# The front's last three stores issued in the attention block, and the first gate diagonals formed in the front

### Which function is being tuned?

```python
x = x + attn_a(layernorm(x))      # 16 heads of 16, gated relative-position bias
x = x + ffn_int8(layernorm(x))
x = x + attn_b(layernorm(x))      # causal, 4 key heads
x = x + ffn_int8(layernorm(x))
# attn_a:
q, k, v = (split_heads(h @ W.T + b) for W, b in ((Wq, bq), (Wk, bk), (Wv, bv)))
gates = sigmoid((split_heads(h) @ gru_W.T + gru_b).reshape(B, H, N, 2, 4).sum(-1))
gate_out = gates[..., 0:1] * (gates[..., 1:2] * gru_const - 1.0) + 2.0
scores = q @ k.T / 4 + gate_out * rel_embed[buckets]      # N = 1024
out = softmax(scores) @ v
out = out @ Wo.T + bo
```

### Which lines change?

The front no longer issues its last three stores (the last key parts, and the second sequence's gates in two forms); SyncE issues them first in the attention block. The halved identity and the first group's eight diagonals are formed by GpSimd in the front, after the first sequence's gates and key differences. They and the front's `parts` now lie in the memory of the attention's probabilities, so the first group's diagonals no longer lie in `item`, and GpSimd writes the second group's there without waiting for the first group's maxima.

```diff
+            probabilities = first.enter_context(nc.sbuf_tensor("probabilities", [P, 2, G, N], F32))
+            ident_half = first.enter_context(nc.sbuf_tensor("ident_half", [P, HALF], F32))
             qkv_left = front_a(nc, a, residual.start, ident, identb, eps, qw, rs, tabs, tabsb, skew, far_rows,
-                               gall, q1, k1, kd1, g1, gate1, v1, B, shared, tables_in, first_group, life)
+                               gall, q1, k1, kd1, g1, gate1, v1, B, shared, tables_in, first_group, life,
+                               probabilities, ident_half)
...
-        parts = sb("parts", [P, QK, 3, N], BF16)
-        dparts = sb("difference_parts", [P, KE, 2, N // 2], BF16)
+        spare = probabilities[:].rearrange("p b g n -> p (b g n)").bitcast(BF16)
+        parts = spare[:, 0:QK * 3 * N].rearrange("p (j s n) -> p j s n", j=QK, s=3)
+        first_diagonals = spare[:, QK * 3 * N:].rearrange("p (t g c) -> p t g c", t=NT, g=G)
...
+        def write_qk(sp, b, j):
+            dst = (q1, k1)[j // KE][b, :, (j % KE) * P:(j % KE + 1) * P, :]
+            sp.dma_start(dst.rearrange("s p n -> p s n"), parts[:, j]).then_inc(s_qk_out[j], 16)
+
+        def write_gates(sp, b):
+            sp.dma_start(g1[b].rearrange("s h n -> (s h) n"), gT[:]).then_inc(s_g_out, 16)
+            sp.dma_start(gate1[b], gate_rows[:].rearrange("h k n -> h (k n)")).then_inc(s_g_out, 16)
+
+        def store_last(sp):
+            write_qk(sp, B - 1, KE + 1)
+            write_gates(sp, B - 1)
...
-                store_qk(1, KE + 1)
-                store_gates(1)
...
+                def diagonals_of_first_group():
+
+                    pool.wait_ge(w_in, 16 * W_LOADS)
+                    pool.tensor_tensor(ident_half[:], ident[:, 0:HALF], ident[:, HALF:], ALU.add).then_inc(s_half, 1)
+                    pool.wait_ge(s_half, 1)
+                    wait_gates_stored(pool, 0)
+                    for t in range(NT):
+                        gate = gall[:, 0, :, t, 0:G].rearrange("p k g -> p g k").unsqueeze(3).to_broadcast([P, G, 2, HALF])
+                        pool.tensor_tensor(first_diagonals[:, t].rearrange("p g (k c) -> p g k c", k=2),
+                                           ident_half[:].unsqueeze(1).unsqueeze(1).to_broadcast([P, G, 2, HALF]), gate,
+                                           ALU.mult)
...
                 for b in range(B):
                     gate_steps(b)
                     for m in range(KE):
                         key_differences(b, m)
+                    if b == 0:
+                        diagonals_of_first_group()
...
-        prob = sb("prob", [P, 2, G, N], F32)
+        prob = sb("prob", [P, 2, G, N], F32) if causal else far[-2]
...
                 if not causal:
+                    pending.store_last(sp)
                     pending.wait_stored(sp, 0)
                 load(0, 1)
                 if not causal:
...
+                        elif not causal:
+                            pending.wait_parts_stored(sp, B - 1)
                         load(b2, h2)
...
-                    pool.tensor_tensor(ident_half[:], ident[:, 0:HALF], ident[:, HALF:], ALU.add).then_inc(s_blank, 1)
-                    pool.wait_ge(s_blank, 1)
-                    for t in range(NT):
-                        diagonals(0, 0, t)
-                    pool.wait_ge(s_dgb, NT)
                     for n in range(1, SETS):
                         pool.memset(KA[n][BLANK_ROW:BLANK_ROW + D], 0.0).then_inc(s_blank, 1)
-                        pool.wait_ge(s_blank, n + 1)
+                        pool.wait_ge(s_blank, n)
 
                     for t in range(NT):
-                        pool.wait_ge(s_max, MAX_0 + max_through[t])
                         diagonals(*following(0, 0), t)
...
+                    diagonal = (pending.first_diagonals if first_of_all else DGB)[row, i, g, :]
+                    row_tile(bank, c0 // 2, c1 // 2, rows, diagonal, moving, True)
...
-                    if u % G == 0:
-                        pe.wait_ge(s_dgb, NT * n + i + 1)
+                    if u % G == 0 and n > 0:
+                        pe.wait_ge(s_dgb, NT * (n - 1) + i + 1)
                     wait_past(pe, s_above, done_before(n, u))
-                    bias(pair_banks(n, u)[1], i, g, hg, 1)
+                    bias(pair_banks(n, u)[1], i, g, hg, 1, n == 0)
...
-                    pe.wait_ge(s_blank, SETS)
+                    pe.wait_ge(s_blank, SETS - 1)
...
```

More of the change, by code:

```diff
@@ L170, in build_kernel @@
                            first.enter_context(nc.sbuf_tensor("first_differences", [EVEN_ROW, G, N // 2], BF16)))
+            probabilities = first.enter_context(nc.sbuf_tensor("probabilities", [P, 2, G, N], F32))
+            ident_half = first.enter_context(nc.sbuf_tensor("ident_half", [P, HALF], F32))
             qkv_left = front_a(nc, a, residual.start, ident, identb, eps, qw, rs, tabs, tabsb, skew, far_rows,
-                               gall, q1, k1, kd1, g1, gate1, v1, B, shared, tables_in, first_group, life)
+                               gall, q1, k1, kd1, g1, gate1, v1, B, shared, tables_in, first_group, life,
+                               probabilities, ident_half)
             first_rest = attend(nc, "A", B, life, ident, identb, q1, k1, v1, o1, i1, shared, first_group, qkv_left,
                                 (a["wo"], a["bo"]),
-                                far=(kd1, g1, gate1, far_rows, gall, tabs, tabsb, tables_in),
+                                far=(kd1, g1, gate1, far_rows, gall, tabs, tabsb, tables_in, probabilities, ident_half),
                                 selectors=(a["isel"], a["mask"]), following_residual=(residual, a["x"]))
@@ L252, with __init__ @@
 class Front:
-    def __init__(self, load_table, wait_parts_stored, wait_gates_stored, wait_stored):
+    def __init__(self, load_table, wait_parts_stored, wait_gates_stored, wait_stored, store_last, first_diagonals):
         self.load_table, self.wait_parts_stored = load_table, wait_parts_stored
         self.wait_gates_stored, self.wait_stored = wait_gates_stored, wait_stored
+        self.store_last, self.first_diagonals = store_last, first_diagonals
 class Rest:
@@ L272, in front_a @@
 def front_a(nc, a, scratch, ident, identb, eps, qw, rs, tabs, tabsb, skew, far_rows, gall, q1, k1, kd1, g1, gate1, vt, B, shared,
-            tables_in, first_group, life):
+            tables_in, first_group, life, probabilities, ident_half):
     QK = 2 * KE
@@ L330, in front_a @@
         row_f32 = sb("row_f32", [H, RELW], F32)
+        dparts = sb("difference_parts", [P, KE, 2, N // 2], BF16)
         far = sb("far", [6 * H, 8], F32)
@@ L394, in front_a @@
         KD = 3
+        s_half = sem("half_identity")
         s_strip = sem("table_strips_stored")
@@ L486, in store_qk @@
                     sp.wait_ge(s_cut, QK * b + PLACE[j] + 1)
-                    dst = (q1, k1)[j // KE][b, :, (j % KE) * P:(j % KE + 1) * P, :]
-                    sp.dma_start(dst.rearrange("s p n -> p s n"), parts[:, j]).then_inc(s_qk_out[j], 16)
+                    write_qk(sp, b, j)
                 def store_differences(b, m):
@@ L496, in store_gates @@
                     sp.wait_ge(s_gT, b + 1)
-                    sp.dma_start(g1[b].rearrange("s h n -> (s h) n"), gT[:]).then_inc(s_g_out, 16)
-                    sp.dma_start(gate1[b], gate_rows[:].rearrange("h k n -> h (k n)")).then_inc(s_g_out, 16)
+                    write_gates(sp, b)
                 def swap_gates(b):
@@ L918, in _ @@
                     project_qk(b, 3)
-    return Front(load_table, wait_parts_stored, wait_gates_stored, wait_stored)
+    return Front(load_table, wait_parts_stored, wait_gates_stored, wait_stored, store_last, first_diagonals)
 def attend(nc, tag, B, life, ident, identb, q, k, values, o, inverse, shared, early, pending, next_weights, far=None,
@@ L964, in attend @@
         if not causal:
-            kd, g1, gate, far_rows, gall, tabs, tabsb, (bf16_tables_in, f32_tables_in) = far
+            kd, g1, gate, far_rows, gall, tabs, tabsb, (bf16_tables_in, f32_tables_in), _, ident_half = far
             table_landed = 16 * P // STRIP
@@ L969, in attend @@
             near = sb("near", [P, 2, NEAR], F32)
-            ident_half = sb("ident_half", [P, HALF], F32)
             DGB = shared.item[:].rearrange("p k n -> p (k n)").bitcast(BF16).rearrange("p (t g c) -> p t g c", t=NT, g=G)
@@ L984, in attend @@
         s_zero = None if causal else sem("difference_rows_cleared")
-        s_blank = None if causal else sem("half_identity_and_key_rows_cleared")
+        s_blank = None if causal else sem("key_rows_cleared")
         s_diff = None if causal else sem("odd_less_even_ready")
@@ L1633, in row_tile, with bias @@
                     return x
-                def bias(bank, i, g, hg, odd):
+                def bias(bank, i, g, hg, odd, first_of_all):
                     c0, c1 = max(0, P * i - BEFORE), min(N, P * (i + 1) + BEFORE)
@@ L1645, in bias @@
```

(11 more changed lines are left out.)

### Where does the old version spend its time?

One profiled execution on the slowest core, in us unless ns is written; L12 is line 12 of the kernel. 1 busy time (PEld: TensorE's weight loads), 2 busy tenths in 40 slices (PEclk: granted clock), 3 DMA queues, 4 the chain that ended last, 5 costly groups with the idle time before them and its releaser, 6 DMA issues. The chain is left out here.

```text
span 967.6 us, 22368 instructions; the slowest of 8 cores (959.3 to 967.6 us)
## 1 busy us (share of the span) xinstructions
PE 826.1 (85%) x8464; PEld 346.9 (36%) x8464; DVE 712.3 (74%) x1701; ACT 639.6 (66%) x817; POOL 465.4 (48%) x539
## 2 busy tenths in 40 slices
PE   3984799999999999999987573868999999998852
PEld 2552333333333333333224442323443344432441
DVE  4866978888888887888655967397887788871287
ACT  1446789999999999999883243424656666667411
POOL 8337868787878787876683100290111122122100
PEclk9977899999999999999998786767999999998875
DMA  7596792573836253630403304225116321302211
GB/s 168 83 265 193 127 171 56 106 136 91 155 86 113 77 86 91 89 90 15 135 16 107 121 1 109 61 41 126 34 27 159 56 47 17 53 14 63 61 44 44
DMA packets 70235, 85.52 MB, mean 88 GB/s; under 512 B 22626, under 2 KB 43026, under 8 KB 69903
## 3 DMA queue, kind: packets, MB, share of 16 engines
q1 hardware_dynamic: 65967, 80.40, 39.9%
q10 hardware_dynamic: 3664, 3.41, 1.3%
q0 software_dynamic: 496, 0.26, 0.1%
HBM read 60.69 MB, written 22.09 MB: 86 GB/s over the span
## 5 line engine op out<-in xcount | busy, mean ns | idle before, releaser
L1391 POOL TENSOR_TENSOR Anear<-Agates,tabs 128x484 f32<-128x484 f32 (+2 forms) x256 | 240.2, 942 | 84.0 <-DVE Asc L1557 79.8
L1464 ACT ACTIVATE Aprob<-Asc 128x1024 f32<-128x1024 f32 x256 | 261.1, 1020 | 8.3 <-DVE Asc L1557 7.1
L1557 DVE TENSOR_TENSOR Asc<-Asc,Anear 128x484 f32<-128x484 f32 (+2 forms) x256 | 156.3, 611 | 85.7 <-PE Asc L1622 84.7
L1464 ACT ACTIVATE Cprob<-Csc 128x1024 f32<-128x1024 f32 (+4 forms) x176 | 150.1, 871 | 80.8 <-PE Csc L1614 80.5
L1755 PE MATMUL Aop<-Aprob,values 128*17 128x256 f32 (+2 forms) x2048 | 158.2, 385 | 3.0 <-ACT Aprob L1464 1.3
L1495 DVE CUSTOM_DVE_ANT_0 Aabove<-Amp,Aabove 128x512 f32<-128x512 f32 x230 | 157.1, 683 | 2.4 <-PE Amp L1631 1.3
L1441 ACT ACTIVATE Aabove<-Amp 128x512 f32<-128x512 f32 x230 | 137.6, 598 | 25.5 <-PE Amp L1631 12.8
L1360 POOL TENSOR_SCALAR_AFFINE_SELECT Cprob<-Cprob 128x512 f32<-128x512 f32 x64 | 40.6, 635 | 201.5 <-ACT Cprob L1464 201.5
L1507 DVE TENSOR_REDUCE Cmx<-Cmp 128x1 f32<-128x512 f32 (+2 forms) x164 | 107.0, 685 | 26.4 <-PE Cmp L1709 12.9
L1622 PE MATMUL Asc<-AQA,AKA 115*128 115x512 bf16 (+9 forms) x440 | 97.5, 325 | 4.5 <-ACT Aprob L1464 4.5
L1755 PE MATMUL Cop<-Cprob,next_v 128*17 128x128 f32 (+1 forms) x1728 | 93.8, 315 | 1.4 <-POOL Cprob L1360 1.1
(11 more groups left out here) (287 smaller groups left out, 1232.7 us busy)
## 6 DMA issues: line engine op xcount, KB each, us to landing
Agates<-gate SPq DMA_DIRECT2D x16, 1024.0 KB, 6.3
AQA<-q SPq DMA_DIRECT2D x35, 128.0 KB
o<-group_out SPq DMA_DIRECT2D x64, 64.0 KB, 2.1
tabs<-skew SPq DMA_DIRECT2D x32, 121.0 KB, 5.2
AKA<-k SPq DMA_DIRECT2D x30, 128.0 KB
CQA<-q SPq DMA_DIRECT2D x30, 128.0 KB
q<-parts SPq DMA_DIRECT2D x4, 768.0 KB, 4.9
k<-parts SPq DMA_DIRECT2D x4, 768.0 KB, 5.9
```

The lines of the kernel that those rows point to most:

```text
L1391: pool.tensor_tensor(near[:, u % 2, 0:hi - lo], gates[:, g, lo:hi], tabs[:, hg * G + g, place], ALU.mult).then_inc(s_prod, 1)
L1464: act.activation(prob[:, j % 2, heads[0]:heads[-1] + 1, lo:], score_view(u, heads, lo), ACT.Exp).then_inc(s_exp, 1)
L1557: vec.tensor_tensor(sc[:, u % 2, lo:hi], sc[:, u % 2, lo:hi], near[:, u % 2, 0:hi - lo], ALU.add).then_inc(s_near, 1)
```

### How long did it take before?

| | |
|---|---|
| time, median of 3 runs | 983.83 us (973.57 to 989.18) |
| profiled execution | 969.33 us, span of its slowest core (core 5) 967.6 us |
| spans of the eight cores | 959.3 to 967.6 us |
| busy share of the span | PE 85%, DVE 74%, ACT 66%, POOL 48% |
| 75 to 90 us (front's end), core 5 | PE 5.78 of 15 us, DVE 10.86, granted PE clock 0.79 |
| 90 to 112 us (first group's maxima) | PE 16.62 of 22 us, DVE 19.01, granted PE clock 0.83 |
| 112 to 122 us (second group begins) | PE 4.94 of 10 us, DVE 7.82, granted PE clock 0.62 |

### Did it help?

Slower: a run takes 1.1% more time than it did.

| | before | changed |
|---|---|---|
| time, median (range) of 22 runs each | 980.27 us (968.83 to 1060.17) | 986.54 us (980.32 to 1064.13) |
| ratio | | 1.0108, 95% interval 1.0076 to 1.014 |
| profiled execution, time and slowest span | 969.33 us, 967.6 us | 984.78 us, 983.1 us |
| spans of the eight cores | 959.3 to 967.6 us | 972.6 to 983.1 us |

The kernel is slower by 1.08%, some 10.5 us. The ratio leaves out runs in which one half of the chip was held back by a lower clock, so it isn't the ratio of the two medians.

The account below looks back on a forecast made before the run. The second group's start was taken as bound by SyncE's load queue (constant rows, selector). Terms: 0 to -2 us from the earlier start, 0 to +1.6 in the front, near -0.5 in all; 983 us, 973 to 990 in 8 cases of 10.

Parts of the forecast that it names:

- the step with the front: First block: GpSimd's diagonals run past the 69.55 us gap end, delaying the second sequence's gate steps, 0 to +1.6 us.
- The head start of the second block: Where the blocks meet: the first group's maxima begin 4.0 us sooner, near 89.3 us.
- Its two terms: Where the blocks meet: stores (2.7 us) and halved identity with first diagonal (about 1.3 us) leave the wait.
- It reaches nothing: Second group's start: loads again issued at about 92.5 us, head start mostly becomes waiting; 0 to -2 us reach the end.
- The delay of the gate steps: Front, second sequence: diagonals until about 71.2 us, past 69.55, delay gate steps, then gate turn before last projection; up to 1.6 us.
- The gap: Front: GpSimd's 8.2 us of diagonals go into a 10.12 us gap before the second sequence's gate steps, ending at 69.55 us.
- The landing of the store: Front: first gates' stores, issued up to 58.5 us, take some 4.6 us to land, so diagonals start about 62.7 us.
- The operations: Front: GpSimd's diagonals, 8.2 us of work, run from about 62.7 to 71.2 us.
- The strongest way to the other side: Whole front delay passes through, displaced stores hold second group's loads 2 to 3 us, clock falls in longer wait; about 988 us.

### Why was the prediction wrong?

The forecast was 983 us, no change that counts, with the loss in the front (the first block) put at 0 to 1.6 us. The main cause of the measured 1.0108 is the step with the front: GpSimd's eight diagonals of the first group stand ahead of the second sequence's gate steps, TensorE turns those gates before its last projection, and so the end of the front is delayed by 11.5 us in the mean of the cores, not by at most 1.6. With the diagonals in front as the only change the kernel took 1.0125 of the time before (1.007 to 1.018). With the diagonals still in the front, but GpSimd waiting only for its gate table and TensorE turning the gates after its last projection, VectorE ended its front work 19.0 us behind the reciprocal that feeds the gate steps (18.5 before the change, 30.0 with it), and the ratio was 1.0023 (0.9926 to 1.0119).

The measured median of 986.5 us lies within the stated 973 to 990 us. That is owed to the width of the range, which covers the scatter of single executions, and not to the mechanism, which the forecast had ending near -0.5 us.

Point by point:

- **The head start of the second block, 4.0 us: right.** TensorE began 1.3 us after VectorE's last front work instead of 5.4 us, 4.1 us sooner. Its two terms were right too: with only the stores deferred it began 2.7 us sooner (forecast 2.7), with only the diagonals in front 1.4 us (about 1.3).
- **It reaches nothing: right for the changed kernel.** SyncE issues the deferred stores ahead of the second group's loads, whose first is issued 4.5 us after the front's end where it was 4.6 before. VectorE takes up the selectors 30.1 us after it (29.9 before), and the first exponential comes after 36.6 us (36.4 before).
- **The delay of the gate steps, up to 1.6 us: the step that failed.** The path was named rightly (gate steps, gate turn, last projection), its size was not. Before the change the gate steps began at 65.9 us in the mean of the cores, 0.1 us behind the reciprocal; now they begin at 74.2 us, 8.2 us behind it. That is 8.3 us later (the reciprocal itself is 0.2 us later), from three terms:
  - *The gap was that of one core: 5.3 us instead of 1.6.* The forecast took GpSimd's idle 10.12 us, up to 69.55 us, from core 5, whose granted clock from 50 to 62 us was 0.59 (near the lower of TensorE's two levels, 1.2 of 2.4 GHz). Two more cores, at 0.62 and 0.72 there, had gaps of 10.01 and 9.77 us; the five at 1.00 had 7.14 or 7.15, which ended as early as 63.47 us. With the diagonals' forecast end of 71.2 us, the mean of the cores' gate steps already gives 5.3 us.
  - *The landing of the store: 1.0 us more.* The forecast knew that the diagonals wait for the first gates' store, but gave it 4.6 us to land. On core 5 of the kernel before, the second sequence's store, issued at 89.22 us, took 4.6 us; the first sequence's, issued at 58.06 us, took 6.4. The diagonals began at 63.7 us in the mean (65.16 on core 5) and not at 62.7. With the wait narrowed to the gate table's own transfer the front was 7.3 us shorter than in the changed kernel.
  - *The operations are longer in the front than in the second block: 2.0 us more.* Eight diagonals took 8.2 us in the second block, and the forecast had them from 62.7 to 71.2, 8.5 us; in the front they took 10.5 us in the mean, and 12.09 us on core 5. Both engines stretch: on core 5 a two-input VectorE operation of 1.24 us took 2.04 us, and a GpSimd product of 0.46 us took 1.44 us.
- **What stands behind** adds the rest. The gate steps took 7.4 us instead of 5.5, then came 0.5 us more from the gates' end to the last projection, and 1.0 us more from there to the end of the front. The 1.0 us is TensorE, which came back slower from its wait for the gates: on core 0 it was idle for 9.5 us up to 79.77 us, the granted clock from 80.0 to 82.3 us was 0.50, and the last eight projection products took 4.82 us instead of 3.65 (4.69 in the mean of the cores). The sum is 8.1 + 1.9 + 0.5 + 1.0 = 11.5 us, counted from the reciprocal.
- **The strongest way to the other side** was the right kind (the front's whole delay passes through), at 988 us, but had the front's delay at 1.6 us and most of its size from the deferred stores. With the stores deferred alone the ratio was 1.0052 (1.0003 to 1.0101), a small loss at most, and in the changed kernel the stretch behind the front isn't appreciably longer than before (36.6 us, before 36.4).

That the stretch of the diagonals comes from what VectorE does beside them is seen within the changed kernel. On core 6 VectorE's first operation with two inputs in SBUF, the on-chip memory, began 0.3 us before the eighth diagonal ended; on core 5 such operations ran for 8.2 of the diagonals' 12.09 us. Core 6:

```profile
61.69 8.22 POOL L633 TENSOR_TENSOR probabilities<-ident_half,gall 128x512 bf16<-128x512 f32 x8 [2.67 <-DMA gate<-group_out]
...
69.63 1.37 DVE L755 TENSOR_TENSOR rest<-item,probabilities 128x1024 f32<-128x1024 f32 x1 [1.89 <-ACT probabilities L828]
```

The Trainium skill, on its page "SBUF — State Buffer", in "Who interferes with whom", would have one expect this: a VectorE instruction with two SBUF inputs and a GpSimd instruction that reads SBUF contend for one read interface, and the one that starts second waits. The trace agrees: in the changed kernel the same eight diagonals took 8.2 us on core 6, ahead of VectorE's two-input operations, and 10.1 to 12.1 us among them on the seven other cores. Taken alone this isn't the cause: with both waits mended the gate steps were still long (8.4 us), and the front was within 0.5 us of the one before.

Left open: what makes the stretch from the front's end to the first exponential 36.4 to 39.8 us long in these kernels. It goes with the landing of the selectors. The one of 64 KB landed, in the mean of the cores, 6.0 us after its issue before the change and 6.3 us in the changed kernel (36.4 and 36.6 us), but 8.3 us with the stores deferred alone (39.3 us) and 8.5 us in the kernel with both waits mended and the stores issued in the front (39.8 us). So it didn't follow the place of the stores, and what sets it isn't shown.

### What carries over to other kernels?

An idle gap of an engine is only as long as on the core where it is shortest, and only if what fills it can start when the gap does: read the gap on all cores, and the wait of the new work with it, at the time when it will wait. Before work is put in front of anything on an engine that runs in order, ask who waits for what then comes later; here an engine that was busy 48% of the time held up the others at the front's end. A head start in a block is worth nothing while a queue of transfers, whose order the change leaves as it was, sets the next step.

### What was not expected of the hardware?

- The same eight GpSimd products took 8.22 us on one core of the changed kernel and 12.09 us on another, as VectorE's two-input operations ran beside them for 0.3 us and for 8.2 us.
- Of two cores with the same program, one had a granted clock of 0.59 from 50 to 62 us and the other 1.00, and a gap of GpSimd behind it was 10.12 us on the first and 7.14 us on the second.
- The same transfer of 64 KB into the selectors' buffer landed 5.0 us after its issue in one kernel, 7.7 us in a second and 8.8 us in a third, on the same core number.
